# One transfer in place of two for each block of a mixture-of-experts loop

## What was changed

The row and its record are loaded together in one transfer of 1,280 bytes a row. The buffer is asked for again when the block in it has been transposed and both its weight and its destinations have been taken. The waits that held the record back until a scatter had landed become waits of ScalarE and VectorE for GpSimd's count of scatters that have passed their own wait. The loop's buffers are laid out anew; `act_g` lies over `sT`.

```diff
-        xg = part(R * C).rearrange("p (s c) -> p s c", s=R)
+        xr = part(R * XW).rearrange("p (s c) -> p s c", s=R)
...
-        act_g = part(2 * M).rearrange("p (s m) -> p s m", s=2)
...
-        rec = part(R * (XW - C)).rearrange("p (s w) -> p s w", s=R)
         pair_weight = part(R)
+        act_g = sT[:, :, :].rearrange("p m n -> p (m n)")[:, 0:2 * M].rearrange("p (s m) -> p s m", s=2)
...
             def load_rows(c, col):
-                sp.dma_start(xg[:, c, :], pair_rows[bass.ds(col, P), 0:C]).then_inc(x_loaded[c], 16)
-
-            def load_records(c, col):
-                sp.dma_start(rec[:, c, :], pair_rows[bass.ds(col, P), C:XW]).then_inc(rec_loaded[c], 16)
+                sp.dma_start(xr[:, c, :], pair_rows[bass.ds(col, P), :]).then_inc(x_loaded[c], 16)
...
-                cols = load_values(sp, SP, 1, turn, 0)
-                for c in range(R):
-                    if not last:
+                if not last:
+                    cols = load_values(sp, SP, 1, turn, 0)
+                    for c in range(R):
                         sp.wait_ge(x_turned, R * turn + c + 1)
+                        sp.wait_ge(weight_ready, R * turn + c + 1)
+                        sp.wait_ge(dest_ready, R * turn + c + 1)
                         load_rows(c, cols[c + R])
-                    wait(sp, scattered[c], 16 * turn)
-                    load_records(c, cols[c])
...
             def pick_weight(c, turn, e):
-                act_e.wait_ge(rec_loaded[c], 16 * turn + 16)
-                nc.scalar.activation(pair_weight[:, c:c + 1], rec[:, c, bass.ds(e, 1)], ACT.Copy).then_inc(weight_ready, 1)
+                act_e.wait_ge(x_loaded[c], 16 * turn + 16)
+                nc.scalar.activation(pair_weight[:, c:c + 1], xr[:, c, bass.ds(e + C, 1)], ACT.Copy).then_inc(weight_ready, 1)
...
             def weigh(c, n):
                 act_e.wait_ge(y_done, n + 1)
+                if not isinstance(n, int) or n >= R:
+                    act_e.wait_ge(pool_passed, n - 1)
                 act_e.wait_ge(weight_ready, n + 1)
...
             def bound_tokens(c, turn, n):
-                dve.wait_ge(rec_loaded[c], 16 * turn + 16)
-                V.tensor_tensor(dest[:, c:c + 1], rec[:, c, E:E + 1].bitcast(i32), bad_rows[:, bass.ds(n, 1)],
+                dve.wait_ge(x_loaded[c], 16 * turn + 16)
+                if not isinstance(n, int) or n >= R:
+                    dve.wait_ge(pool_passed, n - 1)
+                V.tensor_tensor(dest[:, c:c + 1], xr[:, c, C + E:C + E + 1].bitcast(i32), bad_rows[:, bass.ds(n, 1)],
...
-                    last = nc.tensor.transpose(banks[0][:, k * P:(k + 1) * P], xg[:, s, k * P:(k + 1) * P], ident[:, :])
+                    last = nc.tensor.transpose(banks[0][:, k * P:(k + 1) * P], xr[:, s, k * P:(k + 1) * P], ident[:, :])
```

More of the change, by code:

```diff
@@ L165, in build_block @@
         R = 4
-        xg = part(R * C).rearrange("p (s c) -> p s c", s=R)
+        xr = part(R * XW).rearrange("p (s c) -> p s c", s=R)
         xT = part(2 * C).rearrange("p (s k n) -> p s k n", s=2, k=KC)
+        part = shared_part(tok_buf[:, NT * C // 2:], NT * C // 2)
         aT = part(2 * 2 * P).rearrange("p (s m n) -> p s m n", s=2, m=2)
-        part = shared_part(tok_buf[:, NT * C // 2:], NT * C // 2)
         yw = part(R * C).rearrange("p (s c) -> p s c", s=R)
-        act_g = part(2 * M).rearrange("p (s m) -> p s m", s=2)
         act = part(2 * M).rearrange("p (s m) -> p s m", s=2)
-        rec = part(R * (XW - C)).rearrange("p (s w) -> p s w", s=R)
         pair_weight = part(R)
+        act_g = sT[:, :, :].rearrange("p m n -> p (m n)")[:, 0:2 * M].rearrange("p (s m) -> p s m", s=2)
         map_i = down[96:97, 0:2 * MAP_W + 1].bitcast(i32)
@@ L205, in build_block @@
         gb_ready, gb_stored, gb_back = sem("gate_rows_ready"), sem("gate_rows_stored"), sem("gate_rows_back")
-        rec_loaded = [sem(f"block_records_loaded{s}") for s in range(R)]
         x_loaded = [sem(f"block_rows_loaded{s}") for s in range(R)]
```

## The computation

```python
h = _layernorm(x) * (1 + cb) + sb
scores = sigmoid(h @ w_router)                      # (T, 32)
combine = zeros.at[t, topk_idx].add(topk_w)         # six of 32 per token
g = einsum('th,ehm->etm', h, gate_w)                # 256 -> 176
u = einsum('th,ehm->etm', h, up_w)
eo = einsum('etm,emh->eth', silu(g) * u, down_w)    # 176 -> 256
routed = einsum('te,eth->th', combine, eo)
x = x + gb * (routed + shared)
```

## Baseline

| what | number |
|---|---|
| time, median of 3 runs | 573.98 us (571.91 to 575.28) |
| profiled execution | 572.64 us, span 570.9 us |
| PE busy | 471.4 us (83%) |
| POOL busy | 287.5 us (50%) |
| DVE / ACT busy | 216.5 / 178.8 us |
| first to last scatter (L594) | 256.8 to 541.2 us |

### Profiler output for the unedited kernel

The page is one execution under the profiler, slowest core; times in us unless marked ns, Lnnn a source line. Parts: engine busy times, 40 slices in busy tenths (PEclk is TensorE's granted clock), DMA queues, the critical chain, the costliest instruction groups (busy, mean ns, idle before and its releaser), DMA issues.

```text
span 570.9 us, 9410 instructions
## 1 busy us (share of the span) xinstructions
PE 471.4 (83%) x1970; PEld 318.8 (56%) x1971; DVE 216.5 (38%) x738; ACT 178.8 (31%) x529; POOL 287.5 (50%) x257
## 2 busy tenths in 40 slices
PE   4898988986695999378999999999999999997500
PEld 4454755475434555246766667676777676774400
DVE  1826565465458120012223323332333232322147
ACT  2221323221110212113434444444544444543300
POOL 2402500077777777604564655655655655655521
PEclk9999978997596999868999999999999999999855
DMA  8999610035588974438657666657657556665385
GB/s 279 356 340 354 250 37 1 1 127 190 152 270 275 342 257 170 152 86 215 106 92 111 106 99 108 111 96 116 111 92 127 95 97 117 106 103 95 43 252 206
DMA packets 94400, 89.09 MB, mean 156 GB/s; under 512 B 22601, under 2 KB 88619, under 8 KB 94380
## 3 DMA queue, kind: packets, MB, share of 16 engines
q1 hardware_dynamic: 72492, 58.43, 34.3%
q0 software_dynamic: 19584, 28.33, 27.0%
q10 hardware_dynamic: 2304, 2.10, 1.1%
HBM read 46.88 MB, written 42.99 MB: 157 GB/s over the span
## 4 chain that ended last, share of the span: by engine, by line
DMA 26%; PE 24%; POOL 17%; issue 12%; DVE 6%; SPq 5%; ACTq 5%; ACT 3%; POOLq 0%; DVEq 0%
POOL pair_rows L567 16%; DMA token_sums<-tok_buf,dest 15%; DMA tok_buf<-pair_rows 9%; PE bank L1422 6%; PE bank L1244 4%; ACTq L369 4%; PE bank L1437 3%; SPq L369 3%; PE bank L1230 3%; ACT tok_buf L777 1%; DVE XH L1139 1%; DMA XH<-in_L_attn_x 1%; DVE gate_up L1138 1%; PE bank L1146 1%; PE bank L1178 1%
## 5 line engine op out<-in xcount | busy, mean ns | idle before, releaser
L594 POOL DMA_INDIRECT token_sums<-tok_buf,dest x104 | 161.9, 1557 | 141.0 <-ACT tok_buf L777 55.7
L1422 PE MATMUL bank<-gate_up,tok_buf 128*128 x416 | 144.6, 470 | 7.7 <-DVE tok_buf L1095 7.7
L567 POOL DMA_INDIRECT pair_rows<-XH,rows_i x96 | 95.0, 989 | 62.7 <-DVE rows_i L1020 34.6
L1437 PE MATMUL bank<-down,tok_buf 88*128 x416 | 109.8, 386 | 0.0
L1422 PEld LDWEIGHTS bank<-gate_up,tok_buf 128*128 128x128 f32 x416 | 78.1, 193 | 43.0 <-issue 16.9
L1437 PEld LDWEIGHTS bank<-down,tok_buf 88*128 88x128 f32 x416 | 71.1, 191 | 7.6 <-issue 0.3
L1095 DVE COPY tok_buf<-bank 128x256 f32<-128x256 f32 x104 | 44.2, 425 | 78.7 <-PE bank L1415 77.2
L759 ACT ACTIVATE tok_buf<-bank 128x176 f32<-128x176 f32 x104 | 33.0, 317 | 95.0 <-issue 52.0
L777 ACT ACTIVATE tok_buf<-bank,tok_buf 128x256 f32<-128x256 f32 x104 | 49.0, 471 | 30.4 <-PE bank L1437 30.2
L1415 PE MATMUL bank<-ident,tok_buf 128*128 128x128 f32 x208 | 41.6, 282 | 15.1 <-DMA tok_buf<-pair_rows 12.0
L1105 DVE TENSOR_TENSOR dest<-tok_buf,bad_rows 128x1 int32<-128x1 int32 x104 | 16.6, 159 | 98.3 <-DMA tok_buf<-pair_rows 95.8
(11 more groups left out here) (150 smaller groups left out, 418.2 us busy)
## 6 DMA issues: line engine op xcount, KB each, us to landing
tok_buf<-pair_rows SPq DMA_DIRECT2D x104, 128.0 KB, 2.7
gate_up<-in_L_ffn_gate_w SPq DMA_DIRECT2D x8, 704.0 KB, 8.5
gate_up<-in_L_ffn_up_w SPq DMA_DIRECT2D x8, 704.0 KB, 8.6
down<-in_L_ffn_down_w SPq DMA_DIRECT2D x2, 2816.0 KB
pair_rows<-sh_rows SPq DMA_DIRECT2D x1, 5120.0 KB, 18.9
gate_up<-token_sums SPq DMA_DIRECT2D x16, 256.0 KB, 5.8
tok_buf<-pair_rows SPq DMA_DIRECT2D x104, 32.0 KB, 2.3
XH<-in_L_attn_x SPq DMA_DIRECT2D x4, 512.0 KB, 10.2
```

What stands on the lines that cost most here:

```text
L567: nc.gpsimd.indirect_dma_start(out=pair_rows, out_offset=bass.IndirectOffsetOnAxis(ap=rows_i[:, t, k:k + 1], axis=0), in_=XH[:, t, :], in_ ...
L594: nc.gpsimd.indirect_dma_start(out=token_sums[c % 2], out_offset=bass.IndirectOffsetOnAxis(ap=dest[:, c:c + 1], axis=0), in_=yw[:, c, :], ...
L1422: last = mm(banks[1 + c % 2][:, 0:M2], xT[:, c % 2, k, :], gate_up[:, bass.ds(e * (KC * M2) + k * M2, M2)], start=k == 0, stop=k == KC - 1)
L1437: last = mm(banks[4 + c % 2][:, 0:C], aT[0:KD, c % 2, m, :], down[0:KD, bass.ds(e * C + m * E * C, C)], start=m == 0, stop=m == 1)
```

## Measured

Slower: a run takes 0.59% more time than it did.

The changed kernel takes 577.44 us (median of 39 runs, 574.2 to 579.89) against 574.19 us before (39 runs). The ratio is 1.0059, with a 95% interval from 1.0044 to 1.0074: slower by 0.6%. The forecast of slower holds; the forecast of 8 us, and where they are lost, do not.

A forecast was written before the change was run, and what follows sets the result against it. The prediction took TensorE as the expert loop's floor, with late row requests lengthening a turn from 10.54 to 10.9 us: 0.35 us times 26 turns, 9 us more. It forecast 582 us, range 562 to 597.

The forecast's parts named there:

- The forecast of slower: Whole kernel: the change makes it slower, chance 0.55, against 0.30 for faster and 0.15 for same.
- the forecast of 8 us: Whole kernel: a predicted time of 582 us, the loss placed in the 26 turns of the expert loop.
- TensorE's step of 2.49 us is the floor: Expert loop: an undisturbed block takes TensorE 2.49 us, so a turn of four blocks could take 9.96 us.
- with no slack: Expert loop: asking 2.20 us after the transpose plus 2.7 us landing uses 4.90 of the 4.98 us available.
- Once a turn TensorE would wait 0.66 us: Expert loop: ScalarE's load of expert numbers delays the weight; rows need 8.13 us against 7.47, a turn of 10.62 us.
- another 0.2 to 0.3 us for larger rows and their spread: Expert loop: rows of 160 KB and spread of landings add this each turn, making it 10.9 us.
- The 10.54 us: Expert loop before the change: length of a turn, from ScalarE's loads at 406.44 and 438.06, three turns apart.
- The first and last blocks would change little: Start and end of the expert loop: little change claimed, no size given.
- The other side: Expert loop: rows land in under 2.4 us, TensorE never waits, nearly all of 15 us won; faster had chance 0.30.

## Review

### Why the direction was right and the size and place were wrong

The main cause: the changed kernel asks for a block's rows so late that a large transfer in the same queue, ahead of them, becomes a stall. At the end of the first turn of four blocks SyncE fetches 2 MB of residual rows (the input that the result is added to at the end). It asks for the rows of block 8, the ninth, only behind that fetch; they land after 7.16 us in place of 2.7, and TensorE stands still for 5.85 us. From the transpose of block 0 to that of block 8 the changed kernel takes 28.56 us, the one before 23.71: 4.85 us lost, and 2.5 us won back elsewhere in the profiled executions. In the kernel before the same rows landed after 6.5 us, but they had been asked for 7.36 us earlier, counted from block 0's transpose, and TensorE did not wait for them. With that fetch moved to the last turn the changed kernel took 571.92 us, against 573.53 us of the kernel before on the same chip. With the fetch cut to one partition in both kernels, the changed one takes 569.5 us and the one before 570.78 us: the loss is gone.

In the trace the rows of block 8 waited for their own queue: from 265 to 270 us it moved 1,310 rows of the fetch and none of a block, while 180 rows of scatters went through in another queue. The queue's rule is in the Trainium skill, DMA: Bandwidth & Descriptors, section Queues, rings and completion order: a queue's descriptors are consumed in ring order on each DMA engine. The trace agrees: the first row of block 8 starts at 270.54 us, 4.12 us after it was asked for.

- *TensorE's step of 2.49 us is the floor.* Right as a floor: 524.23 - 521.74 = 2.49 us after the change too. But few steps reach it; the middle one of the 95 steps from block 8 on takes 2.58 us before and 2.60 us after.
- *Rows would be asked for at the end of step n and needed at the start of step n+2, with no slack.* Right. TensorE's waits for rows were none inside the loop before; afterwards there are 17 of them, 15.1 us in all with the stall. With only the taking of the weight moved to the head of ScalarE's step, the idle time of TensorE from 274 to 520 us fell from 8.60 to 3.69 us and the kernel took 566.78 us.
- *Once a turn TensorE would wait 0.66 us, and another 0.2 to 0.3 us for larger rows and their spread, so a turn would take 10.9 us against 10.54, and 26 turns 9 us more.* This is the mis-sized term, and its base is what was wrong. From block 8 on a turn took 11.00 us on average before and 10.97 us after. The 10.54 us came from three turns between 406 and 438 us, where few of the old waits fell: of the 40 us from 400 to 440 TensorE was idle for 0.42, of the 246 us from 274 to 520 for 10.15. The prediction named the waits that the change removes and then left them out of its sum. From block 8 to the last down product the changed kernel is 0.86 us faster, not 9 us slower. That its turn came near 10.9 us is in part luck: TensorE was idle for 8.60 us from 274 to 520 us, some 0.38 us a turn and not 0.9, on steps longer than the floor. 160 KB landed in the same median 2.7 us as 128 KB. (The sum itself slips by a little: 573.98 and 9 are 583 us, and the forecast was 582.)
- *The first and last blocks would change little.* This step failed, and it held the measured outcome: the 4.85 us are lost in the first turns. That the kernel came out slower is therefore luck in part: the cause named, late asking, acted, but where the prediction saw no change, and where it put the loss there was none. The diff leaves the residual fetch where it stood, but what follows it in the queue had become urgent. In single profiled executions, up to block 8, the change without the fetch's bytes costs 3.06 us (23.69 against 20.63 us), of which 1.43 us go when SyncE does not issue the fetch there at all (22.26 us); the fetch without the change costs 3.08 us (23.71 against 20.63 us); together it is 7.93 us, 1.79 us more than the sum.
- *The other side: rows land in under 2.4 us and all waits vanish, 561 us.* It did not come about; the rows' median stayed at 2.7 us. The early taking of the weight shows that much of the room was there all the same, by asking sooner.

Not settled is whether the change without the residual fetch is a small gain: 569.5 against 570.78 us stand with ratios whose intervals overlap. Nor did a run put the fetch on another queue, so how much of the 7.16 us is the order in the queue and how much are full DMA engines stays open.

### What to carry to other kernels

When a change makes a load be asked for later, look for every large transfer in the same queue, also those that the change does not touch: what used to be hidden by an early request becomes a stall. Count the issuing too: the four transfers of the fetch kept SyncE for 3.29 us before it could ask for the urgent one. Count a buffer's release from the last reader's place in its engine's program order, and move that reader forward before deepening the buffer; here one moved line brought the ratio to the kernel before from 1.0059 to 0.9888, while the merge of two transfers alone had made it slower. And take the base of a sum from the whole loop, with the waits that the change removes taken off it.

### What the runs showed of the hardware that was not expected

The stall of 5.85 us before block 8 costs more than its length. TensorE's granted clock by stretches, in the changed kernel, during and after it (us, busy times, granted clock third from the end):

```profile
267.00:273.60 6.60, 0.77 (x3) 0.19 (x1) 0.00 (x0) 0.50 (x3) 1.56 (x1) 0.79 0.95 261
273.60:276.20 2.60, 2.58 (x8) 2.23 (x9) 0.74 (x3) 0.38 (x1) 0.00 (x0) 0.50 0.33 51
...
278.10:283.00 4.90, 4.90 (x24) 3.56 (x23) 1.68 (x6) 2.16 (x8) 2.83 (x2) 1.00 0.49 95
```

The mean falls to 0.79 in the idle stretch. For 2.6 us after it TensorE is granted 0.50 of its full speed, 1.2 in place of 2.4 GHz, and the step of block 8 (273.62 to 278.14) takes 4.52 us in place of 2.49. In the kernel before, 2.19 us of idle time were followed by a step of 273.00 - 269.37 = 3.63 us, at a mean of 0.60:

```profile
267.50:271.80 4.30, 4.25 (x12) 3.14 (x13) 0.98 (x4) 1.29 (x5) 2.24 (x2) 0.60 0.79 110
```

So of the changed kernel's time from block 8 on, about 2 us are still the stall's, and about 1.1 us in the kernel before.
